# Inputs of the first scans of a Mamba block made by TensorE through diagonals of B, and two biases added in PSUM

### What is the reference?

```python
def _layernorm(x, eps=1e-5): return (x - mean(x)) / sqrt(var(x) + eps)     # over the 128 features

def mamba(x):                           # x (2, 1024, 128), DI = 256, 16 states, 4 taps
    x, z = split(x @ in_proj_w)
    x = silu(sum(conv_w[:, k] * xpad[:, k:k + L] for k in range(4)) + conv_b)
    dt_low, B, C = split(x @ x_proj_w, [64, 80])
    dt = softplus(dt_low @ dt_proj_w + dt_bias)
    A = -exp(A_log)
    for t in range(L):                  # the recurrence, 256 channels x 16 states
        h = exp(dt[t] * A) * h + dt[t] * B[t] * x[t]
        y[t] = sum(h * C[t])            # over the states
    return ((y + D_param * x) * silu(z)) @ out_proj_w

def ffn(x):                             # 8 experts, the 2 best of the softmax weigh in
    cw = top2_weights(softmax(x @ Wg + bg))
    out = sum(cw[:, e] * (gelu(x @ W1[e] + b1[e]) @ W2[e] + b2[e]) for e in range(8))
    return _layernorm(out) * gamma + beta

x = x + 0.5 * ffn(_layernorm(x))
x = x + mamba(_layernorm(x))
x = x + 0.5 * ffn(_layernorm(x))
```

### Which lines change?

- First half of the own unit (k = 0): the drive is no longer made by VectorE or GpSimd from a B that was spread over the partitions by DMA. TensorE turns dt·u so that tokens lie on partitions ("turn_dtu", copied to SBUF by ScalarE). An additional product of x_proj gives B with tokens on partitions, and GpSimd makes diagonal matrices of it ("spread"). A matmul of the two is a drive of two states, 128 x 512, in PSUM ("feed", into two banks in turn). A further matmul adds the state that comes in, times the first decay, to the first column of each lane ("seed").
- The four first-half scans of 1032 columns become eight of 512 that read their drive from PSUM. The extra column of each lane is gone; a carry to the second half is now a product and a sum, with the first decays of both halves in a small tile "edge" (one VectorE and one ScalarE instruction).
- The convolution's bias is one more matmul of 33 rows for each half of the channels; the bias of dt is one more row of dt_proj's matmul. So silu takes one instruction on ScalarE and one on VectorE where it took two and three, and the maximum with 0 of dt is one instruction of ScalarE where it was two of VectorE; the absolute value is one where it was two. A factor 0.5 moves into x_proj's weights and dt·u.
- GpSimd makes four drives of the earlier units where it made five, and no own one.
- All engines' lists are new. Eight heating matmuls remain of eleven ("heat").

```diff
--- before.py
+++ after.py
...
-2, fold 2 9, drive 2 5, join 1, fold 2 10, ratio 3, dt_read 3, fold 2 11, softplus 3, fold 2 12, z_silu, fold 2 13,
-fold 2 14, drive 3 1, fold 2 15, drive 3 0, drive 4 1, join 2, drive 4 2, scan 0 2, scan 0 1, carry 2, scan 0 0,
-carry 1, carry 0, drive 4 0, seen 0 0, drive 3 3, seen 0 1, seen 0 2, scan 0 3, carry 3, seen 0 3, scan 1 0, y_gate
-0, seen 1 0, m_add 0, pre_norm 2, pre_apply 2, scan 1 1, scan 1 2, drive 4 3, seen 1 2, seen 1 1, scan 1 3,
-route_top 2, seen 1 3, route_rest 2, y_gate 1, m_add 1, gate 4 0, pre_norm 3, gate 4 1, gate 4 2, pre_apply 3, gate
...
+fold 2 10, drive 2 6, fold 2 11, ratio 3, fold 2 12, softplus 3, fold 2 13, fold 2 14, z_silu, fold 2 15, drive 4 2,
+drive 4 0, edge, join 2, drive 4 3, scan 0 0, scan 0 1, drive 4 1, scan 0 2, carry 0, scan 0 3, seen 0 0, carry 1,
+scan 0 4, scan 0 5, seen 0 1, carry 2, scan 0 6, scan 0 7, seen 0 2, scan 1 0, carry 3, seen 0 3, scan 1 1, y_gate
+0, seen 1 0, m_add 0, pre_norm 2, pre_apply 2, seen 1 1, route_top 2, scan 1 2, seen 1 2, scan 1 3, seen 1 3,
+route_rest 2, y_gate 1, m_add 1, pre_norm 3, gate 4 0, pre_apply 3, gate 4 1, gate 4 2, gate 4 3, route_top 3,
...
-pre_norm 0, pre_norm 1, beta 0, beta 1, out_norm 0, m_norm 0, drive 0 1, out_norm 1, m_norm 1, drive 1 2, drive 1 7,
-out_norm 2, m_norm 2, drive 2 6, drive 2 7, out_norm 3, m_norm 3, drive 3 2, pre_norm 2, pre_norm 3, beta 2, beta 3,
-out_norm 4, out_norm 5""",
+pre_norm 0, pre_norm 1, beta 0, beta 1, halve, out_norm 0, m_norm 0, out_norm 1, m_norm 1, drive 1 3, drive 1 4,
+out_norm 2, m_norm 2, drive 2 2, drive 2 3, out_norm 3, m_norm 3, spread 0, spread 1, spread 2, spread 3, pre_norm
+2, beta 2, pre_norm 3, out_norm 4, beta 3, out_norm 5""",
...
-    RUN = 4 * W + 8
+    RUN = 4 * W
...
-        dtw_sb = sb("dtw_sb", [R, DI])
+        dtw_sb = sb("dtw_sb", [R + 2 * NS + 1, DI])
+
+        conv_bias = sb("conv_bias", [33, DI], F32R)
+        one_r = sb("one_r", [P, 1], F32R)
...
+        def drive_part(g):
+
+            return drive[:, g // 2, g % 2 * 2 * W:g % 2 * 2 * W + 2 * W]
+
+        def decay_part(g):
+            return decay_run(0, g // 2)[:, g % 2 * 2 * W:g % 2 * 2 * W + 2 * W]
+
+        def spread(q):
+
+            return (after[0][:, :, 0:W], after[1][:, :, 0:W], sp_b[:, :, :], sp_c[:, :, :])[SPREADS.index(("spread", q))]
+
+        def fed(g):
+
+            return (p_y[1], p_mix)[FEEDS.index(("feed", g)) % 2]
...
+            def spread_b(q):
+                spread_free(q)
+                pool.wait_ge(b_turned, 1)
+                x = ident[:, :].rearrange("p (a b t) -> p a b t", a=1, b=1).to_broadcast([P, 2, 2, P])
+                b = b_own[:, 4 * q:4 * q + 4].rearrange("p (a b t) -> p a b t", a=2, t=1).to_broadcast([P, 2, 2, P])
+                g_.tensor_tensor(spread(q).rearrange("p a (b t) -> p a b t", t=P), x, b, ALU.mult).then_inc(spread_made, 1)
...
             def silu(u):
                 dve.wait_ge(x_tanh, u + 1)
-                v.tensor_scalar(tanh_x[:, :, :], tanh_x[:, :, :], 0.5, 0.5, ALU.mult, ALU.add).then_inc(x_sigmoid, 1)
                 if u >= 1:
                     dve.wait_ge(xdbl_made, u)
                     dve.wait_ge(dtu_made, u)
-                dve.wait_ge(x_sigmoid, u + 1)
-                for h in range(H):
-                    last = v.scalar_tensor_tensor(u_sb[:, h, :], p_mix[:, h * W:h * W + W], convb_col[:, h:h + 1],
-                                                  tanh_x[:, h, :], ALU.add, ALU.mult)
-                last.then_inc(u_made, 1)
+                v.scalar_tensor_tensor(flat(u_sb[:, :, :]), flat(tanh_x[:, :, :]), 1.0, p_mix[:, 0:H * W], ALU.add,
+                                       ALU.mult).then_inc(u_made, 1)
 
...
+                if u == OWN:
+                    v.tensor_copy(b_own[:, :], p_mix[:, W:W + NS]).then_inc(b_turned, 1)
+                v.tensor_copy(xdbl[0:R + 2 * NS, :], p_mix[0:R + 2 * NS, 0:W]).then_inc(xdbl_read, 1)
 
...
                 if u < OWN:
 
-                    dve.wait_ge(ld_mix, 64)
-                    v.scalar_tensor_tensor(dtu_part(u), d, keep_sb[:, u + 1:u + 2], u_sb[:, :, :], ALU.mult,
+                    dve.wait_ge(halved, 2)
+                    v.scalar_tensor_tensor(dtu_part(u), d, half_keep[:, u + 1:u + 2], u_sb[:, :, :], ALU.mult,
                                            ALU.mult).then_inc(dtu_made, 1)
                 else:
-                    v.tensor_tensor(dtu_part(u), d, u_sb[:, :, :], ALU.mult).then_inc(dtu_made, 1)
+                    v.scalar_tensor_tensor(dtu_part(u), d, 0.5, u_sb[:, :, :], ALU.mult, ALU.mult).then_inc(dtu_made, 1)
...
                     dve.wait_ge(joined, 2 * (r - 1))
                 v.tensor_tensor(faded[:, r], faded[:, r], part[:, r - 1], ALU.mult).then_inc(joined, 1)
                 dve.wait_ge(joined, 2 * r - 1)
-                if r < OWN - 1:
-                    v.tensor_tensor(part[:, r], faded[:, r], part[:, r], ALU.add).then_inc(joined, 1)
+                v.tensor_tensor(part[:, r], faded[:, r], part[:, r], ALU.add).then_inc(joined, 1)
+                if r == OWN - 1:
+                    dve.wait_ge(edge_made, 1)
+                    dve.wait_ge(joined, 2 * r)
+                    v.tensor_tensor(edge[:, 0], edge[:, 0], part[:, r], ALU.mult).then_inc(joined, 1)
+
+            def edges():
+
+                dve.wait_ge(sp, softplus_done(OWN))
+                dve.wait_ge(a_made, 2)
+                for k in range(2):
+                    t = dt_own[:, :, P * k:P * k + 1].rearrange("p (a h) t -> p a (h t)", a=1).to_broadcast([P, NS, H])
+                    last = v.tensor_tensor(edge[:, k], a_neg[:, :, :].rearrange("p h n -> p n h"), t, ALU.mult)
+                last.then_inc(edging, 1)
+
+            def scan(k, q):
+
+                if k == 0:
+                    dve.wait_ge(decay_made, nth("act", "decay", 0, q // 2))
+                    dve.wait_ge(seeded, nth("pe", "seed", q))
+                    dve.wait_ge(folded, len(FOLDS))
+                    v.tensor_tensor_scan(drive_part(q), decay_part(q), fed(q)[:, :], 0.0,
+                                         ALU.mult, ALU.add).then_inc(scanned, 1)
                 else:
-                    v.tensor_tensor(columns_at(0, 0), flat(faded[:, r]), flat(part[:, r]), ALU.add).then_inc(joined, 1)
-
-            def scan(k, q):
-                dve.wait_ge(decay_made, nth("act", "decay", k, q))
-                dve.wait_ge(*driven(OWN + k, q))
-                if k == 0:
-                    dve.wait_ge(joined, 2 * (OWN - 1))
-                else:
-                    dve.wait_ge(carried, nth("dve", "carry", q))
-                x = drive_run(k, q)
-                v.tensor_tensor_scan(x, decay_run(k, q), x, 0.0, ALU.mult, ALU.add).then_inc(scanned, 1)
+                    dve.wait_ge(decay_made, nth("act", "decay", 1, q))
+                    dve.wait_ge(carried, 2 * nth("dve", "carry", q))
+                    x = drive_run(1, q)
+                    v.tensor_tensor_scan(x, decay_run(1, q), x, 0.0, ALU.mult, ALU.add).then_inc(scanned, 1)
 
             def carry(q):
-                dve.wait_ge(scanned, nth("dve", "scan", 0, q))
-                dve.wait_ge(folded, folds_of(OWN - 1, 2 * (QUARTERS + q) + 1))
-                v.tensor_copy(columns_at(1, 0, q, 1), columns_at(0, P, q, 1)).then_inc(carried, 1)
+
+                dve.wait_ge(scanned, scanned_by(0, q))
+                dve.wait_ge(edge_made, 1)
+                dve.wait_ge(*driven(OWN + 1, q))
+                x = edge[:, 1, 4 * q:4 * q + 4, :]
+                v.tensor_tensor(x, x, lanes(drive_run(0, q))[:, :, :, P - 1], ALU.mult).then_inc(carried, 1)
+                dve.wait_ge(carried, 2 * nth("dve", "carry", q) - 1)
+                y = lanes(drive_run(1, q))[:, :, :, 0]
+                v.tensor_tensor(y, y, x, ALU.add).then_inc(carried, 1)
...
                 act.wait_ge(x_made, u + 1)
-                act.wait_ge(scaled, 3)
                 wait(act, u_made, u)
                 wait(act, sp, softplus_done(u - 1))
-                for h in range(H):
-                    last = s.activation(tanh_x[:, h, :], p_mix[:, h * W:h * W + W], ACT.Tanh, scale=0.5,
-                                        bias=half_b[:, h:h + 1])
-                last.then_inc(x_tanh, 1)
+                s.activation(flat(tanh_x[:, :, :]), p_mix[:, 0:H * W], ACT.Tanh, scale=0.5).then_inc(x_tanh, 1)
 
...
             def read_dt(u):
                 act.wait_ge(dt_made, u + 1)
                 wait(act, sp, softplus_done(u - 1))
-                for h in range(H):
-                    last = s.activation(sp_r[:, h, :], p_mix[:, h * W:h * W + W], ACT.Abs, bias=dtb_col[:, h:h + 1])
-                last.then_inc(dt_abs, 1)
+                s.activation(flat(sp_r[:, :, :]), p_mix[:, 0:H * W], ACT.Abs).then_inc(dt_abs, 1)
 
             def relu_dt(u):
                 act.wait_ge(dt_made, u + 1)
-                for h in range(H):
```

(102 more changed lines are left out.)

223 lines of the change are left out of this document (111 added, 112 removed).

### What does the profiler show before the change?

One profiled execution on the slowest core, in us unless ns is written; L12 is line 12 of the kernel. 1 busy time (PEld: TensorE's weight loads), 2 busy tenths in 40 slices (PEclk: granted clock), 3 DMA queues, 4 the chain that ended last, 5 costly groups with the idle time before them and its releaser, 6 DMA issues. The chain is left out here.

```text
span 260.9 us, 4679 instructions; the slowest of 8 cores (257.5 to 260.9 us)
## 1 busy us (share of the span) xinstructions
PE 218.0 (84%) x1497; PEld 191.9 (74%) x1497; DVE 197.3 (76%) x578; ACT 191.5 (73%) x454; POOL 39.2 (15%) x59
## 2 busy tenths in 40 slices
PE   7699999999979998698698977767209978999992
PEld 7699999989869896597598876343002858899992
DVE  1768855425998878699959999898999989965412
ACT  2695695559898898995898997469799269619660
POOL 2002031100400110065400028200300010020101
PEclk9999999999997999999689999995555899999998
DMA  5998300004400000640000550005722200000000
GB/s 137 243 257 217 69 1 0 3 5 154 170 1 3 1 3 5 166 160 0 0 1 3 168 160 3 0 1 87 323 63 102 76 0 3 1 0 4 10 3 10
DMA packets 11796, 17.03 MB, mean 65 GB/s; under 512 B 1806, under 2 KB 7932, under 8 KB 11772
## 3 DMA queue, kind: packets, MB, share of 16 engines
q1 hardware_dynamic: 11580, 16.45, 21.5%
q10 hardware_dynamic: 192, 0.28, 0.3%
HBM read 16.47 MB, written 0.26 MB: 64 GB/s over the span
## 5 line engine op out<-in xcount | busy, mean ns | idle before, releaser
L966 ACT ACTIVATE hid<-work,cols 128x256 f32<-128x256 f32 (+1 forms) x192 | 69.7, 447 | 18.9 <-PE work L1079 12.6
L1160 PE MATMUL work<-w,hid 128*128 128x128 f32 x640 | 78.1, 277 | 0.7 <-DVE acc L724 0.6
L1160 PEld LDWEIGHTS work<-w,hid 128*128 128x128 f32 x640 | 74.3, 192 | 2.9 <-DVE acc L724 1.2
L1077 PE MATMUL work<-x_hi,w_hi 128*128 128x256 f32 x128 | 42.6, 333 | 11.0 <-ACT hid L966 7.6
L1033 ACT ACTIVATE p_y<-after,a_neg 128x256 f32<-128x256 f32 x96 | 40.7, 465 | 13.3 <-DVE drive L854 12.9
L724 DVE SCALAR_TENSOR_TENSOR acc<-work,cw,acc 128x128 f32<-128x128 f32 x80 | 24.7, 344 | 17.9 <-PE work L1160 16.3
L1078 PE MATMUL work<-x_lo,w_hi 128*128 128x256 f32 x128 | 37.8, 295 | 0.0
L1079 PE MATMUL work<-x_hi,w_lo 128*128 128x256 f32 x128 | 37.7, 295 | 0.0
L854 DVE SCALAR_TENSOR_TENSOR drive<-p_y,drive 128x256 f32<-128x256 f32 x96 | 35.7, 416 | 2.1 <-ACT p_y L1033 2.0
L1077 PEld LDWEIGHTS work<-x_hi,w_hi 128*128 128x128 f32 x128 | 26.1, 204 | 14.7 <-ACT hid L966 8.1
L443 POOL TENSOR_TENSOR drive<-dtu,bc 128x512 f32<-128x512 f32 x10 | 17.7, 1798 | 65.9 <-DVE dtu L833 40.8
(11 more groups left out here) (156 smaller groups left out, 305.9 us busy)
## 6 DMA issues: line engine op xcount, KB each, us to landing
bc<-bc_scratch SPq DMA_DIRECT2D x20, 512.0 KB, 7.2
w<-in_L_ffn_W SPq DMA_DIRECT2D x8, 256.0 KB, 7.6
w1f<-in_L_ffn_W SPq DMA_DIRECT2D x7, 256.0 KB, 5.7
drive<-in_L_attn_conv_w SPq DMA_DIRECT2D x1, 512.0 KB, 8.4
xs<-in_tokens SPq DMA_DIRECT2D x1, 384.0 KB, 7.1
w1f<-in_L_ffn_W ACTq DMA_DIRECT2D x1, 256.0 KB, 3.7
drive<-in_L_attn_in_proj_w SPq DMA_DIRECT2D x1, 256.0 KB, 6.0
xs<-in_tokens SPq DMA_DIRECT2D x1, 128.0 KB, 3.9
```

The lines of the kernel that those rows point to most:

```text
L966: s.activation(hid_part(f, e, m), bank(("w1", f, e, m))[:, 0:P * PASSES[f][1]], ACT.Gelu, bias=b1_col[:, e * M + m:e * M + m + 1]).then_in ...
L1077: t_.matmul(dst, hi_w, hi_x, start=first, stop=False)
L1160: last = t_.matmul(bank(step)[:, j * D:j * D + D], hid_part(f, e, m)[:, j * P:j * P + P], w2[:, e, m, :], start=m == 0, stop=m == M - 1)
```

### How fast was the old version?

| | before |
|---|---|
| time, median of 3 runs | 262.31 us (261.21 to 264.43) |
| the profiled execution: its time, span of its slowest core | 262.84 us, 260.9 us |
| spans of the eight cores | 257.5 to 260.9 us |
| PE busy | 218.0 us, 84% |
| DVE busy | 197.3 us, 76% |
| ACT busy | 191.5 us, 73% |
| POOL busy | 39.2 us, 15% |

### What was predicted before the run?

The prediction took VectorE to set the pace where the change acts, busy 24.74 of 25 us from 180 to 205 us. It summed 262.3 - 1.2 - 1.3 - 1.8 = 258.0 us, with a range of 254.0 to 262.0.

### What happened to the run time?

Slower: a run takes 2.7% more time than it did.

The kernel became slower: median 270.05 us of 5 runs (268.29 to 272.71) against 262.31. The ratio to the kernel before, run on the same chip, is 1.0272, with a 95% interval of 1.0204 to 1.0340. The profiled execution took 270.66 us and has a span of 268.9 us on its slowest core (before 262.84 and 260.9).

The account below looks back on a forecast made before the run.

Parts of the forecast that it names:

- The scans' stretch, -1.2 us: Own unit's first-half drives and scans: 3.7 us of VectorE drives saved, less added scan, carry and TensorE costs, net about -1.2 us.
- the +0.4 forecast: Own unit's scans: four of 2.30 us become eight of half the width at an estimated 1.2 us each, +0.4 us.
- three drives of 1.22 us: Own unit's stretch: VectorE loses three drives of 1.22 us, 3.7 us in all, coming off the end nearly whole.
- the 0.8 charged: Own unit's scans: TensorE's feeds can take back some of the gain, charged at 0.8 us.
- the strongest way to the other side: TensorE at half clock: eight feeds hold up every scan, FFN stages lose a few us; about 266 us, no separate chance.
- The own unit's chain, -1.3 us: Own unit: VectorE's saving on dt, tanh and silu lies on the path, some 1.3 us.
- VectorE's 1.6 us fewer per unit: Each unit: VectorE loses two 0.48 us dt instructions, one pass over tanh and silu's split, about 1.6 us together.
- The first three units, -1.8 us: First three units: of 4.8 us saved, 1.8 counted, as ScalarE is also busy and one GpSimd drive returns to VectorE.
- The eight bias matmuls on TensorE are small: All units: the added bias matmuls on TensorE were called small and given no time in the sum.

### Why the prediction missed

The main cause, stated outright: about half of the 2.7% is the own unit's chain from its normalised rows to dt·u (transposes, convolution, silu, x_proj, dt, softplus), whose matmuls TensorE ran largely at half clock after standing idle for 2.30 and 1.13 us ahead of the transposes and the convolution. On the one core of the changed kernel that did not idle ahead of the transposes, the convolution ran at full clock. With four heating matmuls put into and beside those holes and nothing else changed, the clock in the convolution rose from 0.53 to 0.66 on seven of eight cores to 1.00 on all eight, the convolution fell from 5.6 to 3.6 us, dt's matmuls went from half to full clock, the chain from 21.1 to 17.6 us, and the kernel from 270.05 to 266.42 us (ratio to the kernel before 1.0128 instead of 1.0272). The other half comes with the operations in the old order too: all of them took 265.42 us (1.0115), the biases alone 264.83 (1.0139), the feeds alone 264.88 (1.0137). The biases lose it in the first FFN. The feeds lose it in the same chain, where dt's matmuls then ran at half clock on all eight cores, and in the scans' stretch.

The forecast was 258.0 us, by three terms: 1.2 us off in the own unit's scans, 1.3 off in its chain, 1.8 off in the first three units.

- *The scans' stretch, -1.2 us: its terms were right, its worth was not.* From dt·u to y the median core needs 43.4 us instead of 45.0, so -1.6. The scans of both halves took 9.43 + 9.13 = 18.56 us on one core after and 18.17 before, the +0.4 forecast, and three drives of 1.22 us went. Only the two feeds ahead of the first scan ran wholly at half clock, 1.9 to 2.0 us each on the slowest core; the six behind took 1.13 us each at full clock, and VectorE waited 0.3 us for them all, not the 0.8 charged. But the gain hangs on the new order: with the feeds alone, in the old order, the stretch took 45.7 us, and with the whole change and the old order from the scans on 45.4. The new order moved work into the second FFN, which grew by 1.3 us, so that of the 1.6 us only 0.3 are left at the end. Of the strongest way to the other side, 266 us, the feeds that hold up every scan did not come about; the few us lost in the FFN stages did.
- *The own unit's chain, -1.3 us: the step that failed most.* It said that VectorE's 1.6 us fewer per unit lie on the path. They do, in part: VectorE's share of silu fell from 1.59 to 0.72 us, and ScalarE's tanh and absolute value by 0.25 each, 1.4 together. The two passes of 0.48 us for dt were not on the path: before, they stood in a wait of VectorE for ScalarE's part of softplus and ended 0.7 us before its next step began (on one core). And each saving is bought on TensorE in the same chain. Of the two bias matmuls one makes the convolution's products start about 0.4 us later and the other lengthens them from 3.08 to 3.62 us, and x_proj's step, with B's second product, takes 1.67 instead of 1.22. At full clock these cancel: 17.6 us with the four heats, 17.5 before. Then comes the clock, +3.6 us, which the forecast weighed for the feeds alone and not for the convolution or for dt's matmuls (1.25 to 2.19 us). The chain's steps alternate between TensorE, ScalarE and VectorE, so VectorE's busy share, from which the forecast argued, does not say what the chain takes.
- *The first three units, -1.8 us: failed.* VectorE did lose work: up to 160 us on one core it is busy 114.69 us instead of 121.33, 6.6 less, yet by the medians the first FFN's last pass ends 2.2 us later (0.7 of it in the last pass, where more cores than before had the lower mean clock, 0.91 against 0.95). The windows of that core, before:

```profile
0.00:160.00 160.00, 143.34 (x1095) 134.25 (x1096) 121.33 (x395) 128.30 (x273) 28.97 (x45) 0.98 0.29 79
```

and after (busy time of TensorE, its weight loads, VectorE, ScalarE and GpSimd, then the clock):

```profile
0.00:160.00 160.00, 144.66 (x1097) 135.80 (x1097) 114.69 (x380) 125.87 (x267) 26.70 (x44) 0.98 0.27 79
```

  TensorE is the busiest engine there, 143 to 145 of 160 us, and got more to do. "The eight bias matmuls on TensorE are small" was the sentence that failed: on one core the matmuls of the convolution's and x_proj's bank took 19.65 us over the first three units where they took 17.30, with 2.18 us of bias matmuls. With the biases alone the third of the first FFN's four passes ends 2.6 us later (124.8 against 122.2 us), with the feeds alone it does not (122.0). That the matmuls' own time makes it, rather than the changed waits around them, is argued from these sums and not shown by itself.
- *Not foreseen at all:* one more fold ahead of the own unit's norm in VectorE's new list, +0.7 us; and the second FFN, +1.3 us, because less of its TensorE work is done when y is ready: on one core 224 of its matmul instructions are left, 27.72 us, where 212 with 26.14 were. With the old order of the tail it is 31.1 us again, as before, but the scans' stretch then loses 2.0.

What stays open: why, with all operations in the old order, the convolution's clock fell on one core of eight (265.42 us), and with the new order from the scans on, which changes only later steps, on six (268.66 us), though TensorE idled for the same 1.61 and 0.27 us ahead in both; and how 1.4% for the biases and 1.4% for the feeds make only 1.2% together, though the intervals allow some 1% of play.

On the clock's direction, the Trainium skill ("TensorE: Matmul & The Clock Gate", section "Part 1: The HAM clock gate (the "warmup" mystery)") says that "the default state is throttled, and activity releases the throttle", with 1.2 and 2.4 GHz as its two levels. The traces here agree: 0.52 of the full clock over 7 us behind 3.16 busy us of 5, and 1.00 behind 4.42.

### What carries over to other kernels?

When an instruction moves from a full engine to another one, price it by the chain in which it stands: what the new engine adds to each step, at the clock that it will have there, against what the old one saves. When lists are laid anew, look at every hole ahead of a chain's matmuls, fill it with heating matmuls, and read the granted clock there on all cores: here two calls were not enough and four were. Busy time taken from an engine that is not the one whose work ends last (6.6 us here) may be worth nothing.

### What did the runs show of the hardware?

A matmul that contracts only 33 rows costs no less than one of 128. Its rows by tile on core 1, with the biases alone (count, then least, median and greatest ns, and the stretch they lie in):

```profile
L1198 PEld LDWEIGHTS p_mix<-one_r,conv_bias x8: 182/182/285, 50.9 to 172.1; 33*128 33x128 f32 x8
L1198 PE MATMUL p_mix<-one_r,conv_bias x8: 344/358/579, 50.9 to 172.1; 33*128 33x256 f32 x8
```

Most of the 128-row matmuls of 256 columns behind it show 0.28 us, and by the convolution's time and its start the two bias matmuls cost the chain 0.9 us, so a bias in PSUM is not cheaper for having one row that matters. The Trainium skill ("TensorE: Matmul & The Clock Gate", section "LDWEIGHTS (loading the stationary operand)") states that a 32x128 weight load takes the time of a 128x128 one; the load of 33 rows took 182 ns here, a 128-row one about 190, which agrees.

A scan whose drive lies in PSUM costs about as much for a column as one whose drive lies in SBUF: 1.22 and 1.21 us for 512 columns from two banks of PSUM, 2.28 us for 1024 from SBUF. Scans of 512 columns from SBUF were not run.

Two heats in the chain left the clock between 0.63 and 1.00 and gave 1.5 us of the kernel's time, four gave 3.6. And it takes little to tip it: with all new operations in the old order the convolution ran at full clock on seven cores (265.42 us), with the new order from the scans on, and the same instructions ahead of the convolution, on two (268.66 us). Where TensorE had idled for 2.30 us ahead of the transposes and no heat stood beside the convolution, its clock was 0.50 to 0.66 on all 16 such cores in three kernels' traces (the changed kernel, the same with the old order from the scans on, and the old operations in the new order); on the eight cores of those traces with a hole of at most 0.32 us there it was 1.00.
